# Gathering the attention values by whole blocks instead of by head, in a fused attention kernel

### What is the reference?

```python
x = x + L0(x)                              # a 32x32 matrix a batch, by index
# second step: B, T, G, HD, BLOCK = 128, 32, 4, 32, 16
k_blocks = k_blocks.at[blk, :, off, :].set(new_k)   # the batch's own rows are
v_blocks = v_blocks.at[blk, :, off, :].set(new_v)   # written to the cache first
k_all = k_blocks[block_tables]             # cache block: [G, BLOCK, HD], 8 KB
v_all = v_blocks[block_tables]
scores = einsum('bghtd,bgsd->bghts', q, k_all) * SCALE
p = softmax(where(allowed, scores, -inf))  # the last 128 keys
x = x + einsum('bghts,bgsd->bghtd', p, v_all).reshape(...) @ Wo.T
x = x + x @ W.T + lowrank(x)               # by adapter
x = x + L3(x)                              # a 32x32 matrix a batch, and a bias
```

### What does the change do?

The values of phases 1 to 3 are gathered as the keys are: three gathers of whole blocks (8 KB a row) from the cache and three from the merged blocks, one a batch, with the slot list of the keys. A store of 12 transfers, in runs of 2 KB, puts them in memory in the order that the loads expect. The key gathers move from batches 16 to 21 of the phase to batches 7 to 9 and 14 to 16. Two buffers leave `q_area`, which now holds a third of the gathered values, for a new tile `deeper`. Phase 0's own values are gathered as before.

```diff
-        v_keys = dram("v_keys", [P, KEYS * HD])
+        v_keys = dram("v_keys", [P, RSP * ROW_G])
         v_keys_by_key = v_keys.rearrange("n (k d) -> k n d", d=HD)
+        v_keys_by_slot = v_keys.rearrange("(b g) (u q e) -> u g b q e", g=G, u=3, q=4)
...
+        v_blocks = (arena[:, 6144:8192], arena[:, 8192:10240], q_area[:, 0:2048])
+        deeper = sb("deeper", [P, 1376])
...
-                    sp.wait_ge(S["v_merged_in"], 16 * RS * (ph + 2))
-                    sp.dma_start(v_keys, v_raw).then_inc(S["v_stored"], 16)
-                    sp.wait_ge(S["v_stored"], 16 * (ph + 1))
+                    sp.wait_ge(S["v_merged_in"], 16 * (RS + 3 * (ph + 1)))
+                    for u in range(3):
+                        for g in range(G):
+                            sp.dma_start(v_keys_by_slot[u, g], v_blocks[u][:, ROW_G * g:ROW_G * g + ROW_G]).then_inc(S["v_stored"], 16)
+                    sp.wait_ge(S["v_stored"], 16 * 3 * G * (ph + 1))
                     load_values(0, 0, 2)
...
+            def gather_values(n, u):
+                g.indirect_dma_start(v_blocks[u], None, (v_by_block, merged_v)[n],
+                                     bass.IndirectOffsetOnAxis(ap=slot_now[:, 3 * n + u:3 * n + u + 1], axis=0),
+                                     bounds_check=(CACHE, NW)[n] - 1, oob_is_err=False
+                                     ).then_inc(S[("v_orig_in", "v_merged_in")[n]], 16)
...
-                        if b == 10:
-                            pool.wait_ge(S["v_orig_in"], 16 * RS * (ph + 2))
+                        if b == 11:
+                            pool.wait_ge(S["v_orig_in"], 16 * (RS + 3 * (ph + 1)))
                             hold(pool)
-                        if b == 19:
+                        if b == 14:
                             pool.wait_ge(S["k_orig_in"], 16 * 3 * (ph + 2))
                             hold(pool)
-                        for n, v0, k0 in ((0, 4, 16), (1, 10, 19)):
-                            for i in range(2 * (b - v0), min(2 * (b - v0) + 2, RS)):
-                                if i >= 0:
-                                    gather(n, 3 + i)
+                        for n, v0, k0 in ((0, 4, 7), (1, 11, 14)):
+                            if 0 <= b - v0 < 3:
+                                gather_values(n, b - v0)
                             if 0 <= b - k0 < 3:
                                 gather(n, b - k0)
```

More of the change, by code:

```diff
@@ L212, in build @@
         shifted = [t.rearrange("p (j k) -> p j k", j=2)
-                   for t in (cut(0, 352), cut(352, 352), cut(704, 352), q_area[:, 1024:1376])]
+                   for t in (cut(0, 352), cut(352, 352), cut(704, 352), deeper[:, 1024:1376])]
         probs = [cut(1056 + 352 * s, 352).rearrange("p (j k) -> p j k", j=2) for s in range(PR)]
         normed = [cut(2464 + 352 * s, 352).rearrange("p (j k) -> p j k", j=2) for s in range(PR)]
-        pT = [cut(3872, 512), cut(4384, 512), q_area[:, 0:512], q_area[:, 512:1024]]
+        pT = [cut(3872, 512), cut(4384, 512), deeper[:, 0:512], deeper[:, 512:1024]]
         masks = [cut(4896 + KEYS * s, KEYS) for s in range(8)]
@@ L582, in phase @@
                                 hold(pool)
-                            pool.wait_ge(S["v_merged_in"], 16 * RS * (ph + 1))
+                            pool.wait_ge(S["v_merged_in"], 16 * (RS + 3 * ph))
                             hold(pool)
@@ L590, in phase @@
                             if later:
-                                pool.wait_ge(S["v_stored"], 16 * ph)
+                                pool.wait_ge(S["v_stored"], 16 * 3 * G * ph)
                             else:
```

### Where does the old version spend its time?

The page is one execution under the profiler, slowest core; times in us unless marked ns, Lnnn a source line. Parts: engine busy times, 40 slices in busy tenths (PEclk is TensorE's granted clock), DMA queues, the critical chain, the costliest instruction groups (busy, mean ns, idle before and its releaser), DMA issues.

```text
span 610.2 us, 12828 instructions
## 1 busy us (share of the span) xinstructions
PE 443.0 (73%) x3649; PEld 326.9 (54%) x3649; DVE 393.3 (64%) x1427; ACT 321.2 (53%) x953; POOL 258.5 (42%) x359
## 2 busy tenths in 40 slices
PE   0031799655366577576999977995997899987997
PEld 0021687544254355454675755673575576665675
DVE  6693499988469666457655756662656774867633
ACT  1210354215223466457585767683577686788661
POOL 4049176673758115785006785106685120312000
PEclk9985799878589697679999988999898999999999
DMA  4799866769988521254657288658169547142001
GB/s 127 91 268 390 311 211 191 188 216 397 415 309 303 188 75 49 55 151 147 225 89 182 64 195 229 240 90 176 42 162 239 223 123 159 16 88 64 2 27 43
DMA packets 125633, 103.13 MB, mean 169 GB/s; under 512 B 94179, under 2 KB 112339, under 8 KB 121592
## 3 DMA queue, kind: packets, MB, share of 16 engines
q1 hardware_dynamic: 105136, 48.92, 30.1%
q0 software_dynamic: 14480, 48.52, 23.7%
q10 hardware_dynamic: 5944, 4.84, 3.4%
HBM read 88.14 MB, written 39.14 MB: 209 GB/s over the span
## 4 chain that ended last, share of the span: by engine, by line
PE 40%; DVE 15%; DMA 14%; issue 13%; ACT 8%; POOL 5%; ACTq 2%; POOLq 2%; DVEq 0%; SPq 0%
PE bank L800 9%; PE bank L753 6%; PE bank L779 6%; DMA ring<-x_T 5%; PE bank L701 4%; PE bank L734 4%; PE bank L715 3%; DVE ring L996 2%; DVE ring L986 2%; ACTq L1236 2%; POOL arena L548 2%; ACT small L1402 2%; POOLq L573 2%; DMA x_T<-ring 2%; POOL ring L574 2%
## 5 line engine op out<-in xcount | busy, mean ns | idle before, releaser
L1385 ACT ACTIVATE ring<-ring 128x176 f32<-128x176 f32 x192 | 82.8, 432 | 93.2 <-DVE ring L1136 93.1
L574 POOL TENSOR_TENSOR ring<-mask_wide,cols 128x176 f32<-128x176 f32 x128 | 63.4, 499 | 127.4 <-DVE ring L1136 106.6
L1136 DVE CUSTOM_DVE_ANT_0 ring<-bank,ring 128x176 f32<-128x176 f32 x192 | 55.6, 337 | 79.5 <-PE bank L753 64.9
L1166 DVE TENSOR_SCALAR ring<-ring 128x176 f32<-128x176 f32 x256 | 81.8, 360 | 4.6
L779 PE MATMUL bank<-ident,ring 128*88 128x128 f32 x512 | 77.2, 293 | 3.3 <-DVE ring L1166 2.4
L779 PEld LDWEIGHTS bank<-ident,ring 128*88 128x88 f32 x512 | 55.5, 130 | 24.3 <-issue 14.4
L753 PE MATMUL bank<-arena,qT_ph 32*64 32x176 f32 x1024 | 57.7, 339 | 14.5 <-issue 7.1
L800 PE MATMUL bank<-ring,arena 88*64 88x128 f32 x512 | 36.9, 288 | 28.7 <-ACT small L1402 15.2
L548 POOL DMA_INDIRECT arena<-in_L_cond_v_blocks,slot_now x44 | 45.0, 1022 | 28.4 <-PE bank L765 17.0
L640 PE MATMUL bank<-wqkv,ring 128*128 128x256 f32 x128 | 34.8, 420 | 27.2 <-ACT ring L1279 27.2
L548 POOL DMA_INDIRECT arena<-merged_v,slot_now x44 | 45.9, 1043 | 17.9 <-issue 15.2
(11 more groups left out here) (221 smaller groups left out, 903.6 us busy)
## 6 DMA issues: line engine op xcount, KB each, us to landing
v_keys<-arena SPq DMA_DIRECT2D x3, 2816.0 KB, 10.7
arena<-v_keys SPq DMA_DIRECT2D x96, 88.0 KB
block_rows<-arena POOLq DMA_DIRECT2D x3, 2048.0 KB, 9.0
arena<-block_rows POOLq DMA_DIRECT2D x3, 2048.0 KB, 12.9
x_T<-ring SPq DMA_DIRECT2D x16, 256.0 KB, 2.2
ring<-x_T SPq DMA_DIRECT2D x16, 256.0 KB, 4.7
q_T<-ring SPq DMA_DIRECT2D x16, 256.0 KB, 6.2
qT_ph<-q_T SPq DMA_DIRECT2D x8, 512.0 KB, 4.6
```

The lines of the kernel that those rows point to most:

```text
L574: g.tensor_tensor(masks[b % 8], mask_wide[:, bass.ds(at, KEYS)], cols[:, 15:16].broadcast_to([P, KEYS]), op=ALU.add).then_inc(S["mask_read ...
L1136: v.tensor_tensor_reduce(out=shifted[b % 4][:, j, :], in0=bank[j][:, KEYS * i:KEYS * i + KEYS], in1=masks[b % 8], scale=-1.0, scalar=3.0e3 ...
L1166: v.tensor_scalar(normed[b % PR][:, j, :], probs[b % PR][:, j, :], p_inv[:, 2 * b + j:2 * b + j + 1], 1.0, ALU.mult, ALU.mult).then_inc(S[ ...
L1385: s_.activation(probs[b % PR][:, j, :], shifted[b % 4][:, j, :], ACT.Exp, scale=-1.0, bias=neg_max[:, 2 * b + j:2 * b + j + 1], accum_out= ...
```

### How fast was the old version?

| what | value |
|---|---|
| time, median of 3 runs | 612.36 us |
| profiled execution: its own time, its span | 612.01 us, 610.2 us |
| busy: TensorE, VectorE, ScalarE, GpSimd | 73%, 64%, 53%, 42% |
| value gathers: from the cache, from the merged blocks | 44 and 44; 45.0 and 45.9 us busy |
| phase 1: first and second group of output matmuls (L701) in the chain | 329.31 and 381.62 us |
| phase 2: the same | 428.89 and 477.53 us |
| phase 3: the same | 516.94 and 562.85 us |
| store of the values, x3 | 2,816 KB, 10.7 us to landing |
| mean granted TensorE clock, 200 to 300 us and 490 to 590 us | 0.80 and 1.00 of full speed |

### What happened to the run time?

The edit saved 3.0% of the run time.

The changed kernel takes 595.1 us (median of 4 runs, 594.07 to 596.06) against 612.4 us: a ratio of 0.970, with a 95% interval of 0.9653 to 0.9748. The profiled execution took 594.4 us, its span 592.6 us against 610.2 us.

What follows compares the result with a forecast made beforehand. GpSimd, issuing gathers between masks, was taken to set the pace in the first half of a phase. Of 25.7 us of waits, 12 us in phase 0 and 5 us in phase 1 would come back, giving 595.5 us, range 587 to 606.

Steps and rivals of the forecast that it cites:

- That VectorE's waits for masks are the bound, 25.7 us: Phases 0 and 1: VectorE waits 17.1 and 8.6 us for masks, so 25.7 us is the most the change can free.
- The masks about 1.9 us apart with one gather a batch: First half of a phase: masks come about 1.9 us apart instead of 3.01 us, just under VectorE's pace.
- The terms of the sum, 12 us for phase 0, 5 for phase 1, nothing later: Gain of 12 us in phase 0, 5 us in phase 1 and nothing in phase 2: 17 us in all.
- The few us that GpSimd's waits for landings at batches 11 and 14 were to cost in phase 0: Batches 11 and 14: GpSimd's added landing waits mostly absorbed, costing a few of the 17 us in phase 0.
- That nothing changes after phase 1: Phase 2: no gain, as VectorE showed no such wait for masks there.
- the predicted 17 us: Whole kernel: the total gain, 12 us from phase 0 and 5 us from phase 1.
- The strongest way to the other side, late values and long stalls from gathers that come close together: Batches 11 and 14: gathers compete with value loads, GpSimd stalls 10 us or more, TensorE waits: 620 us.

### Why was the prediction right, and where it was not?

The main cause is that GpSimd's gather instructions stood between VectorE's masks. The attention runs in four phases of 32 batches; in phases 0 to 2 GpSimd makes a mask for each batch and, between the masks, issues the gathers for the next phase. A gather takes GpSimd about 1.0 us whatever it moves. With two a batch the masks came 3.0 us apart while the other engines need about 2.1 us a batch, and VectorE waited 25.7 us for masks in phases 0 and 1. With one a batch they come 1.7 us apart, and the wait is 1.0 us. With 16 gathers a phase put back that move no data, the kernel took 611.4 us where the kernel before took 615.0, and 20.6 us of the waits were back. With all the old gathers kept and the masks made eleven batches further ahead of them it took 587.8 us. Instructions put back with hardly any data, and masks taken out from behind the gathers: both point at the order of GpSimd's work, not at the transfers.

The step from the waits to the time has two parts that the prediction held as one. TensorE, which gets its work late when a mask is late, was idle for 8.7 us less in phase 0, and its 796 matmuls there were busy for 7.9 us less, at a granted clock of 0.96 in place of 0.86. Phase 0's clock goes with VectorE's waits for masks in every kernel: 0.86 with 17.1 us of waits (before), 0.89 with 12.9 us (16 empty gathers put back), 0.94 with 1.6 us (masks ahead), 0.96 with 1.0 us (the change) and 0.96 with none (the change with the keys gathered late). No run held the clock and took away the waits, so what each is worth by itself is not shown.

- **That VectorE's waits for masks are the bound, 25.7 us:** right. Phases 0 and 1 gained 22.6 us, and the most that was named held. The Trainium skill, page "Perfetto Trace Analysis", section "DMA Instruction — SWDGE (GPSIMD)", says that such an instruction's time in the profile ends when the descriptors are written, not when the data has moved. The trace agrees: in phase 0 the first value gather is over at 233.17 us, 1.03 us after its start, the data of the value gathers landed 4.6 to 8.8 us after their issue, and a gather without any data holds GpSimd as long.
- **The masks about 1.9 us apart with one gather a batch:** they came 1.74 us apart. By the prediction's own terms, 3.01 us less one gather of 1.0 us and its 0.3 us of issue, it would have been 1.7 us.
- **The terms of the sum, 12 us for phase 0, 5 for phase 1, nothing later:** phase 1 gave 6.1 us. Phase 0 was mis-sized: it gave 16.6 us. That this is nearly its whole wait of 17.1 us is no sign that the whole wait came back. TensorE's idle time fell by 8.7 us, so part of the wait did only move elsewhere, as the sum allowed for; the other 7.9 us came with the higher clock, for which the sum had no term.
- **The few us that GpSimd's waits for landings at batches 11 and 14 were to cost in phase 0:** wrong. The view shows 0.2 us of GpSimd waiting for a landing from 210 to 500 us, and beside it stand the 1.1 us in phase 1. Three value gathers, 3 MB, first issued at 232.14 us, had landed when the merged ones were due at 242.89 us.
- **That nothing changes after phase 1:** wrong by 5.3 us in the profiled execution. Phase 3 took 3.0 us more, all of it in one window in which TensorE's granted clock was 0.79 on average, and 0.50, the lower of its two levels (1.2 GHz), from 534.6 to 541.0 us. TensorE had been idle for 1.71 us just before. In the kernel before it is idle for 1.71 us at the same place, and the clock stayed at 1.00. The rest of phase 2 took 1.0 us more, and TensorE's matmuls in it were busy for 1.0 us longer. The turn from phase 1 to phase 2 took 10.1 us in place of 8.8 us; it took 9.4 and 10.0 us in the two other kernels with the new gathers and 8.6 us in the one with the old, and why was not tested. So that the predicted 17 us met the measured 17.3 us is luck in part: a gain 5.6 us larger than forecast was nearly cancelled by a loss that was not forecast.
- **The strongest way to the other side, late values and long stalls from gathers that come close together:** did not happen, with waits of 0.2 and 1.1 us, and no wait of TensorE for values shows in the trace. The store in 12 transfers held up the loads of the values by little: in phase 0 it was 13.1 us from its first issue to their first one, and 12.1 us with the single transfer.

That the kernel before waited 17.1 us in phase 0, 8.6 us in phase 1 and not at all in phase 2, with the same 28 gathers in each, fits where the gathers begin. In phase 0 GpSimd stood 17.0 us for TensorE's transposes of the first values, and issued its first gather at 233.23 us, 14.8 us after the phase's first scores; in phase 1 it began 2.7 us before them (325.82 and 328.48 us), and in phase 2 6.7 us before (417.77 and 424.51 us). No run moved the start alone.

A rival had a rule behind it: the Trainium skill, page "Perfetto Trace Analysis", section "DMA Optimizations", holds that going from 2 KB to 8 KB a transfer can raise throughput much, where the memory is busy and transfers are the limit. No such effect is seen in the time here: with rows of 2 KB kept and the masks moved ahead, the stretch from phase 0's first scores to two thirds of phase 1 took 139.6 us, against 140.6 us with rows of 8 KB. Transfers were not what that stretch waited for.

Open is why the clock fell in phase 3 in two kernels and not in three others, one of which had the same code there, with a pause of TensorE of 1.6 to 1.7 us just before in all five; the change can't be blamed for those 3.0 us from these runs, nor cleared of them.

### What carries over to other kernels?

An engine that is busy 42% of the span can still set the pace where its program puts two kinds of work in one line: read the waits of the engine that needs its results, stage by stage, and compare the spacing of those results with the pace of a stage that has only one kind. Then there are two cures, fewer instructions or results made earlier; here the second alone, with eight more buffers of 704 bytes a partition, gave as much in the stretch as the first. What a removed wait gives back is not the wait itself: look at TensorE's idle time and granted clock in the stage as well. In phase 0 they gave 8.7 and 7.9 us for 16.1 us of waits.

### What did the runs show of the hardware that was not expected?

In the attention phases the instruction of an indirect gather takes GpSimd 1.00 to 1.06 us with rows of 2 KB, with rows of 8 KB, and with every index out of bounds. The granted clock of TensorE in phase 3 fell to 0.79 and 0.80 in two kernels and stayed at 1.00 in the three others: 16.64 and 16.75 us against 13.60 us in the kernel before for the same 128 matmuls. TensorE had been idle for 1.7 us just before in each of these three. In phase 0 its mean granted clock was 0.86 with VectorE waiting 17.1 us for masks, and 0.96 with 1.0 us.
